# Another order of the work of a chunked state-space mixer on five engines

**Trace summary.** How to read it: one execution, slowest core, us unless ns; L and a number is a source line. 1 busy time by engine, 2 the same in 40 slices (tenths; PEclk the granted TensorE clock), 3 DMA queues, 4 the chain that set the end, 5 groups by cost and what they waited for, 6 DMA issues and landing times.

```text
span 1160.9 us, 25151 instructions
## 1 busy us (share of the span) xinstructions
PE 993.9 (86%) x8700; PEld 806.3 (69%) x8700; DVE 965.1 (83%) x1549; ACT 824.2 (71%) x1646; POOL 387.8 (33%) x349
## 2 busy tenths in 40 slices
PE   4953788866898989899998989898989898999995
PEld 2522566544787878778787878787878787787775
DVE  5849522258999999999999999999999999999982
ACT  4945121149688888888887878787888888878772
POOL 2201666210124243333343333333332434333331
PEclk9985899987899999999999999999999999999998
DMA  7968456534344454636363545454555445353541
GB/s 243 326 228 353 141 169 189 136 87 138 128 143 144 144 154 133 175 123 193 119 194 117 185 121 166 132 158 149 157 149 156 147 140 164 122 173 126 172 156 44
DMA packets 141155, 185.60 MB, mean 160 GB/s; under 512 B 19966, under 2 KB 101295, under 8 KB 139616
## 3 DMA queue, kind: packets, MB, share of 16 engines
q1 hardware_dynamic: 114752, 146.70, 37.0%
q0 software_dynamic: 15744, 26.23, 11.2%
q10 hardware_dynamic: 10528, 11.01, 2.8%
HBM read 75.99 MB, written 40.63 MB: 100 GB/s over the span
## 4 chain that ended last, share of the span: by engine, by line
issue 34%; DVE 19%; POOL 14%; PE 5%; ACT 5%; DMA 0%; POOLq 0%; DVEq 0%; SPq 0%; ACTq 0%
POOL state_in L1418 5%; POOL rms L1438 4%; DVE att L1332 3%; POOL plus_tile L1425 3%; POOL plus_tile L1431 2%; DVE prod L1315 2%; DVE prod L1314 2%; ACT L1126 2%; DVE conv L1245 2%; DVE g L1350 1%; PE ps L862 1%; DVE prod L1304 1%; DVE prod L1305 1%; DVE cown L1319 1%; DVE bup L1324 1%
## 5 line engine op out<-in xcount | busy, mean ns | idle before, releaser
L862 PE MATMUL ps<-xn_in,win 128*128 128x256 f32 x1152 | 285.6, 393 | 9.7 <-ACT conv L1058 3.8
L862 PEld LDWEIGHTS ps<-xn_in,win 128*128 128x128 f32 x1152 | 215.7, 195 | 47.2 <-issue 8.8
L1418 POOL TENSOR_TENSOR state_in<-state,cin_s 128x256 f32<-128x256 f32 x56 | 58.8, 1050 | 370.3 <-DVE state L1340 370.3
L1245 DVE SCALAR_TENSOR_TENSOR conv<-x_pre,col,conv 128x512 f32<-128x512 f32 x240 | 163.0, 744 | 10.0 <-ACT conv L1058 10.0
L984 PE MATMUL ps<-wout,g 128*128 128x256 f32 x512 | 126.2, 390 | 9.6 <-DVE g L1350 9.6
L984 PEld LDWEIGHTS ps<-wout,g 128*128 128x128 f32 x512 | 94.3, 192 | 23.9 <-DVE g L1350 11.6
L971 PE MATMUL ps<-att,x_tok 128*64 128x128 f32 x1024 | 72.5, 285 | 43.0 <-DVE att L1332 40.9
L1425 POOL DMA_INDIRECT plus_tile<-expert_d,slot_of x64 | 98.1, 1533 | 16.3 <-issue 15.7
L971 PEld LDWEIGHTS ps<-att,x_tok 128*64 128x64 f32 x1024 | 57.0, 140 | 59.9 <-issue 57.6
L531 POOL DMA_INDIRECT r_tiles<-xn_d,token_of x72 | 68.7, 954 | 84.0 <-POOLq L396 48.5
L1438 POOL TENSOR_TENSOR rms<-ms,cst 128x1 f32<-128x1 f32 x64 | 63.8, 996 | 95.4 <-ACT ms L1164 95.1
(11 more groups left out here) (169 smaller groups left out, 2283.3 us busy)
## 6 DMA issues: line engine op xcount, KB each, us to landing
cin_s<-cin SPq DMA_DIRECT2D x128, 129.0 KB
rep<-bc_d SPq DMA_DIRECT2D x128, 128.0 KB, 2.8
grow_s<-grow SPq DMA_DIRECT2D x128, 128.0 KB
cown_s<-cown SPq DMA_DIRECT2D x128, 128.0 KB, 2.1
bup_s<-bup SPq DMA_DIRECT2D x128, 128.0 KB, 2.0
expert_d<-r_tiles ACTq DMA_DIRECT2D x18, 512.0 KB
xn_d<-r_tokens SPq DMA_DIRECT2D x16, 512.0 KB, 4.6
xnT_d<-r_turned SPq DMA_DIRECT2D x4, 2048.0 KB, 24.0
```

What stands on the lines that cost most here:

```text
L862: last = nc.tensor.matmul(dst, win[:, kt, n * P:(n + 1) * P], xn_in[b][:, kt, :], start=(kt == 0), stop=(kt == KT - 1))
L1245: nc.vector.scalar_tensor_tensor(conv[:, ct, :], x_pre[:, ct, tap:tap + PT], c("conv_w", ct * D_CONV + tap), conv[:, ct, :], ALU.mult, ALU ...
L1418: nc.gpsimd.tensor_tensor(state_in[1 - ch][:, :, :], state[:, :, :], by.broadcast_to([P, PAIRS, HEADDIM]), ALU.mult).then_inc(s["statein"], 1)
```

**Timings so far.**

| | before |
|---|---|
| median of 3 runs | 1161.27 us |
| the profiled execution, its own time | 1162.82 us |
| its span | 1160.9 us |
| TensorE matmul busy | 993.9 us (86%) |
| VectorE busy | 965.1 us (83%) |
| ScalarE busy | 824.2 us (71%) |
| GpSimd busy | 387.8 us (33%) |
| granted TensorE clock, mean | 0.953 |

**Computes.**

```python
zxbcdt = x @ in_proj_w.T                      # z, xBC and dt
xBC = silu(conv_b + sum(xp[:, k:k + L] * conv_w[:, k] for k in range(4)))
theta = clip(theta_base + tanh(x @ theta_w1) @ theta_w2, -pi/2, pi/2)
lambda_eff = lambda_base + eta * theta ** 2
log_z = complex(-lambda_eff * dt, theta * dt)
# per chunk: causal scores between rotated B and rotated C, plus the state carried over
A = exp(cumlog[t] - cumlog[s]) where s <= t
S_total = exp(cumlog) * state + einsum(A * B, x * dt)
y = real(einsum(C, S_total)) + x_ssm * D
g = y * silu(z)
g = g * rsqrt(mean(g * g) + 1e-5) * norm_w
mixer = g @ out_proj_w.T
out = x + mixer + gate * expert[argmax](xn)
```

**Change tried.** No instruction is added or taken away, and no size or buffer is altered: the same steps are called in another order on all five engines. On VectorE `back_final(m, 0)` moves behind the second part of the later macro's convolution, `back_mask(m, 1)` ahead of `back_state(m, 0)` and of `front_cown`, `back_state(m, 1)` ahead of the last part of the convolution, and `front_phase` into the later half of the turn before. On ScalarE `front_exp` and `front_trig` change places, and `front_tok` and `back_seed` come between `back_square(m, 1)` and `back_ms(m, 1)`. The gathers and additions of GpSimd are spread over the turn. The parts ahead of the loops are adapted in the same way; of them only the lines that fall in the shown stretches stand here.

```diff
@@ -844,12 +844,12 @@
                 for m in range(MACROS):
                     load_hidden(m + 3)
                     load_xn(m + 4)
-                    load_dt(m + 3)
                     stack_grow(m + 1)
                     stack_cin(m + 1)
+                    load_dt(m + 3)
+                    stack_bup(m + 1)
                     bounce(m + 2)
                     stack_cown(m + 1)
-                    stack_bup(m + 1)
                     replicate(m + 2)
                     store(m, 0)
                     store(m, 1)
...
+                front_z_a(1)
+                back_scores(0, 0)
                 back_turn(0, 0)
-                back_scores(0, 0)
-                front_z_a(1)
-                front_z_b(1)
                 for m in range(MACROS):
+                    front_z_b(m + 1)
                     back_y(m, 0)
                     back_scores(m, 1)
+                    back_turn(m, 1)
                     back_update(m, 0)
-                    back_turn(m, 1)
                     front_x(m + 3, 0)
+                    front_x(m + 3, 1)
                     front_turn(m + 1, 0)
-                    front_x(m + 3, 1)
+                    front_x(m + 3, 2)
+                    front_x(m + 3, 3)
                     back_out(m, 0)
+                    front_x(m + 3, 4)
+                    front_theta(m + 3)
+                    back_square_sum(m, 0)
+                    back_y(m, 1)
+                    back_update(m, 1)
                     front_turn(m + 1, 1)
-                    front_x(m + 3, 2)
-                    back_square_sum(m, 0)
-                    front_x(m + 3, 3)
-                    back_y(m, 1)
-                    front_theta(m + 3)
-                    front_x(m + 3, 4)
-                    back_update(m, 1)
+                    front_z_a(m + 2)
                     back_out(m, 1)
-                    front_z_a(m + 2)
+                    back_turn(m + 1, 0)
                     back_square_sum(m, 1)
-                    back_turn(m + 1, 0)
                     back_scores(m + 1, 0)
-                    front_z_b(m + 2)
 
             def scalar_mixer(act):
                 @pair
...
+                front_lambda(2)
                 back_b(0, 0)
-                front_lambda(2)
-                front_z(1, 0)
-                front_z(1, 1)
+                front_bpart(1, 0)
                 front_bpart(1, 1)
+                front_round(2)
                 for m in range(MACROS):
-                    front_bpart(m + 1, 0)
+                    front_z(m + 1, 1)
+                    front_silu(m + 2)
+                    back_scale(m, 1)
                     back_b(m, 1)
-                    front_silu(m + 2)
+                    front_x(m + 3, 0)
+                    back_scale(m + 1, 0)
+                    front_x(m + 3, 1)
+                    back_seed(m, 1)
+                    back_square(m, 0)
+                    front_x(m + 3, 2)
                     front_tok(m + 1, 0)
-                    front_x(m + 3, 0)
-                    front_x(m + 3, 1)
-                    back_square(m, 0)
-                    front_round(m + 2)
-                    back_seed(m, 1)
+                    front_x(m + 3, 3)
+                    front_exp(m + 2)
+                    front_x(m + 3, 4)
                     back_ms(m, 0)
-                    front_x(m + 3, 2)
-                    front_x(m + 3, 3)
+                    front_trig(m + 2)
+                    back_square(m, 1)
                     front_tok(m + 1, 1)
-                    front_trig(m + 2)
-                    front_x(m + 3, 4)
-                    back_square(m, 1)
-                    front_exp(m + 2)
                     front_lambda(m + 3)
+                    back_seed(m + 1, 0)
                     back_ms(m, 1)
-                    back_scale(m + 1, 0)
                     back_b(m + 1, 0)
-                    back_seed(m + 1, 0)
                     front_z(m + 2, 0)
-                    back_scale(m + 1, 1)
-                    front_z(m + 2, 1)
+                    front_round(m + 3)
                     front_bpart(m + 2, 1)
+                    front_bpart(m + 2, 0)
 
             def vector_mixer(dve):
                 @pair
...
-                front_clip(2)
-                front_conv(2, 6, 10)
                 back_mask(0, 0)
                 front_conv(2, 10, 15)
+                front_phase(2)
                 for m in range(MACROS):
                     front_cin(m + 1)
                     back_gate(m, 0)
-                    front_phase(m + 2)
+                    front_lamdt(m + 2)
+                    front_frac(m + 2)
+                    front_decay(m + 2)
+                    front_bup(m + 1)
+                    back_mask(m, 1)
                     back_state(m, 0)
-                    back_mask(m, 1)
                     front_cown(m + 1)
-                    front_lamdt(m + 2)
                     front_conv(m + 3, 0, 6)
-                    front_frac(m + 2)
+                    front_conv(m + 3, 6, 10)
+                    front_clip(m + 3)
                     back_final(m, 0)
-                    front_bup(m + 1)
-                    front_conv(m + 3, 6, 10)
                     back_gate(m, 1)
-                    front_decay(m + 2)
-                    front_clip(m + 3)
+                    front_phase(m + 3)
+                    back_state(m, 1)
                     front_conv(m + 3, 10, 15)
-                    back_state(m, 1)
                     front_waves(m + 2)
                     back_final(m, 1)
                     back_mask(m + 1, 0)
...
@@ -1440,18 +1440,17 @@
                 nc.gpsimd.memset(zero_dec[:, :], 0.0).then_inc(m_ready, 1)
                 pool.wait_ge(m_ready, 3)
                 back_gather(0, 0)
-                back_gather(0, 1)
                 back_add_x(0, 0)
-                back_add_x(0, 1)
+                back_gather(1, 0)
                 for m in range(MACROS):
+                    back_gather(m, 1)
                     back_state(m, 0)
-                    back_gather(m + 1, 0)
-                    back_gather(m + 1, 1)
+                    back_add_x(m, 1)
                     back_rms(m, 0)
+                    back_add_x(m + 1, 0)
+                    back_gather(m + 2, 0)
                     back_state(m, 1)
                     back_rms(m, 1)
-                    back_add_x(m + 1, 0)
-                    back_add_x(m + 1, 1)
 
             with nc.Block() as block:
                 @block.sync
```

More of the change, by code:

```diff
@@ L829, in sync_mixer @@
                 load_dt(0)
+                load_dt(1)
                 load_hidden(0)
                 load_hidden(1)
-                load_dt(1)
                 load_hidden(2)
@@ L837, in sync_mixer @@
                 bounce(1)
+                stack_grow(0)
                 load_dt(2)
-                stack_grow(0)
                 stack_cin(0)
@@ L1175, in scalar_mixer @@
                 front_x(0, 0)
-                back_scale(0, 1)
                 front_x(0, 1)
@@ L1184, in scalar_mixer @@
                 front_silu(1)
+                front_round(0)
                 front_tok(0, 0)
-                front_round(0)
                 front_exp(0)
@@ L1189, in scalar_mixer @@
                 front_z(0, 1)
+                front_lambda(1)
                 front_tok(0, 1)
-                front_round(1)
                 back_seed(0, 0)
-                front_lambda(1)
-                front_trig(1)
                 front_bpart(0, 0)
@@ L1198, in scalar_mixer @@
                 front_x(2, 1)
+                front_round(1)
+                front_x(2, 2)
                 front_exp(1)
-                front_x(2, 2)
                 front_x(2, 3)
                 front_x(2, 4)
+                front_trig(1)
+                front_z(1, 0)
+                front_lambda(2)
                 back_b(0, 0)
-                front_lambda(2)
-                front_z(1, 0)
-                front_z(1, 1)
+                front_bpart(1, 0)
                 front_bpart(1, 1)
+                front_round(2)
                 for m in range(MACROS):
-                    front_bpart(m + 1, 0)
+                    front_z(m + 1, 1)
+                    front_silu(m + 2)
+                    back_scale(m, 1)
                     back_b(m, 1)
-                    front_silu(m + 2)
-                    front_tok(m + 1, 0)
-                    front_x(m + 3, 0)
-                    front_x(m + 3, 1)
-                    back_square(m, 0)
-                    front_round(m + 2)
-                    back_seed(m, 1)
+                    front_x(m + 3, 0)
[4 more added lines that the diff above has]
+                    front_x(m + 3, 2)
+                    front_tok(m + 1, 0)
+                    front_x(m + 3, 3)
+                    front_exp(m + 2)
+                    front_x(m + 3, 4)
                     back_ms(m, 0)
-                    front_x(m + 3, 2)
-                    front_x(m + 3, 3)
+                    front_trig(m + 2)
```

(25 more changed lines are left out.)

**Forecast.** The prediction took VectorE, 96% busy, to bound the mixer, with only its idle time able to go: 0.8 us less per pair of turns times 16 pairs, 13 us, so 1161 - 13 = 1148 us, range 1132 to 1166.

**After the run.** The kernel now needs 0.82% more time.

The changed kernel takes 1170.57 us (median of 10 runs, 1165.93 to 1175.69), the kernel before 1160.64 us in the runs beside it: ratio 1.0082, 95% interval 1.0062 to 1.0101. It is slower by 0.8%, and its runs lie further apart than those of before (1159.07 to 1163.21).

A forecast was written before the change was run, and what follows sets the result against it.

The forecast's parts named there:

- the forecast's gain of 0.8 us a pair: VectorE's idle time per pair of turns: 0.8 us less, times 16 pairs, 13 us off the kernel.
- VectorE bounds the mixer, and only its idle time can go: Mixer: VectorE busy 96%, its work stays; only waits can go, 38 us over 32 macros at most.
- the forecast's time: Whole kernel: 1148 us predicted, range 1132 to 1166.
- In turns with a convolution the wait ahead of the final of chunk 1 vanishes: Long turns, VectorE: state step over 3 us earlier, so the final step's 1.02 us late start should vanish.
- The wait for the state update: VectorE, 400 to 1130 us: 3.0 us of waiting, should vanish since state now follows mask and more.
- In turns without convolution that wait grows to about 1.5 us: Short turns, VectorE's final step: wait stays or grows to about 1.5 us, with ScalarE's list ahead about as long.
- TensorE's waiting is off VectorE's path while it keeps up: TensorE's 36.5 us of waiting for the mask does not delay VectorE while TensorE keeps up.
- The sum of 2.4 us idle a pair falling to 1.6: VectorE's idle time per pair of turns: 2.4 us becomes about 1.6 us, 13 us over 16 pairs.
- The strongest other way: Short turns: TensorE and ScalarE late for gate and final, 0.6 us more per pair, 1171 us; slower had chance 0.20.

**Why the prediction was wrong.**

A turn is one macro's pass through the loop; every second one has a convolution (a long turn) and the others have none (short turns). The times of turns are means of twelve of either kind in the middle of the span. The mask is VectorE's step on the scores of a chunk, the final its last step for a chunk.

The main cause of the measured 0.8%: in the short turns, VectorE came to the next mask 0.90 us (mean) before the scores were there, which it had not had to wait for in such turns of the kernel before. The scores need rotated C, copied into another layout through the DMA queue. The new order computes rotated C 2.6 us later in the turn (complete 14.35 us after the turn's first mask, mostly 11.7 before), and in these turns its copy also lands 2.4 us more slowly (4.5 us after the start of its last issue, 2.1 before), at about 21 us. Before, it had landed at about 16 us, 4 us ahead of the scores. With nothing moved but the replication of B and C for the next turn, from right behind the copy to behind the output store, the mask's wait was 0.09 us and the kernel took 1159.4 us instead of 1170.6.

The replication makes 0.8 us of the slower landing. For the rest the traces point at GpSimd's transfers, which the change had moved: with their queue at 50% of the DMA engines' time from the copy's first issue to 3 us after the start of its last, the copy took 3.7 to 4.5 us in five traces, at 31 to 34% 2.8 and 2.9 us, and at about 20% or less 2.1 us in the long turns of every kernel and the short ones of the kernel before. No run moved them alone, so this part is not shown by experiment.

A second cause is as large as half of the first: VectorE's work grew by 0.45 us a pair of turns. Against the forecast's gain of 0.8 us a pair, 0.36 us were lost; of these 1.16 us, 0.71 are idle time and 0.45 are work.

Point by point:

- VectorE bounds the mixer, and only its idle time can go. The bound held. The second half failed: VectorE's work grew from 52.95 to 53.40 us a pair of turns. The state steps had moved next to other neighbours, and GpSimd's state_in (the state times its decay, made after each state step) beside them now lengthens the first subtraction of rotated C (0.69 to 0.99 us in every turn) and the 15 taps of the convolution (744 to 761 ns each, in the long turns), while the first wave product of the short turns got 0.39 us shorter. With the replication moved and the state of chunk 1 ahead of the scans, the kernel took 1160.8 us; with the state of chunk 0 ahead of the mask as well, the subtraction took 0.69 us again and the kernel 1148.6. That this is the forecast's time is chance: it belongs to a kernel with three more moves.
- In turns with a convolution the wait ahead of the final of chunk 1 vanishes, since the state step comes earlier. Right: the idle time of a long turn went from 1.46 to 0.00 us. The wait for the state update went as well. Part of it the forecast had not seen: state_in in these turns now runs beside the convolution and takes 1.05 us, where it had run beside the products of the waves and taken 3.27.
- In turns without convolution that wait grows to about 1.5 us. The direction was right, 0.45 to 1.05 us. The reason was only partly so: I named ScalarE's order, but in ten of the twelve short turns the mean square was there 0.85 us before GpSimd was free of state_in, which took 3.26 us beside VectorE's three products of the waves and had taken 1.00 us in the short turns before. With the state step of chunk 1 alone put ahead of the scans it took 0.67 us and the final's wait was 0.60, but the kernel took 1172.4 us, since the mask still waited for the scores.
- TensorE's waiting is off VectorE's path while it keeps up. This is the step that failed. TensorE was as busy as before (92 to 93%), but it had to stand still for the copy of rotated C, and VectorE for TensorE. The forecast followed each engine's list and left the DMA queue out of the path from rotated C to the mask, so that it put this wait at nothing; it measured 0.90 us a short turn. Before, that path had slack: the scores started right behind TensorE's own column sum and transposes, and no short turn waited for the copy.
- The sum of 2.4 us idle a pair falling to 1.6. Measured: 2.10 falling to 2.01, with 0.45 us more work, so 0.36 us a pair lost where 0.8 were to be gained.
- The strongest other way, TensorE and ScalarE late for gate and final, 1171 us. The time was met by luck, the mechanism was not: the gate waited 0.07 us a short turn, the final waited longer mainly for GpSimd, and the list that was late was the DMA queue's.

What had looked like the best rival after the result was not it. ScalarE has a third table load in each turn, since the exponentials now stand between the silu and the sines. Each takes 1283 ns in the trace, and 31 of them are ScalarE's 39 us. The Trainium skill ("ScalarE: Activation LUTs", What ACT_TABLE_LOAD costs) gives the same 1283 ns for the load. With the old order of sines and exponentials put back alone, ScalarE was 37.5 us less busy and the kernel took 1172.5 us, 1.0069 times the kernel before where the changed kernel takes 1.0082: too close to be told apart.

Open: why the last turns and the end take 3.2 us longer in the changed kernel was not tried. Nor was it tried what GpSimd's transfers alone do to the copy, or the replication alone, as its move also brought the store ahead of it. The median of the changed kernel lies 2.3 us above its profiled execution, while that of the kernel before lies 2.2 us below its own, so the traces show 5.6 us of the measured 9.9. In that trace alone the mask's wait differs from 0.34 to 1.17 us between short turns, and the runs spread by 10 us; that the landing of the copy makes both is likely but only argued.

**What to carry to other kernels.**

When steps are moved between engines' lists, follow every path that leaves the engines: a result that is computed 2.6 us later can be hidden by the compute lists and still be late through a copy, and how fast the copy lands depends on what all other queues move at that time. Look for the slack of each copy before taking it, and keep bulky transfers without hurry away from it. Ask of each wait which others end next to it: the final's wait and the mask's lay in parallel, so shortening the first alone gained nothing. And an instruction's duration depends on its neighbours on the other engine, so a pure reordering can change the work of the fullest engine.

**What the runs showed of the hardware.**

GpSimd's state_in (128 x 256, two operands in SBUF, always the same work) took different times by what VectorE ran beside it: 0.61 to 0.62 us beside the mask, which reads PSUM; 0.67 beside the scans; 1.05 beside the convolution; 2.66 beside the products of rotated C; 3.26 beside the three products of the waves. In the short turns of the kernel before it took 1.00 us beside the waves, and there the first wave product took 1.64 us and not 1.22. GpSimd in a short turn of the changed kernel (start us, us, instruction, idle before):

```profile
751.71 2.66 POOL L1418 TENSOR_TENSOR state_in<-state,cin_s 128x256 f32<-128x256 f32 x1 [10.03 <-DVE state L1339]
...
759.53 3.26 POOL L1418 TENSOR_TENSOR state_in<-state,cin_s 128x256 f32<-128x256 f32 x1 [0.93 <-DVE state L1339]
762.76 0.57 POOL L1438 TENSOR_TENSOR rms<-ms,cst 128x1 f32<-128x1 f32 x1
```

The second state_in ends 0.48 us after the last of the wave products (762.31), so it seems to have waited for the whole row of them. Where it was quick beside work on SBUF, VectorE paid: the scans took 0.4 us a turn more, the convolution 0.3. Beside the products of rotated C both paid, VectorE 0.3 us at the first subtraction. The Trainium skill, "SBUF — State Buffer", section SBUF: two separate sides, says that VectorE and GpSimd share a port pair as an exclusive lock, which an instruction of VectorE with two SBUF inputs takes against a GpSimd instruction that reads SBUF, and the loser blocks. The traces agree in kind: beside work on SBUF at least one of the two was always longer, and only beside the PSUM reader was neither (the mask took 1.21 us with state_in beside it and without).

A copy of 4 x 128 KB landed 2.1 us after the start of its last issue (means of twelve turns) while GpSimd's queue took about 20% or less of the DMA engines' time, even with the four transfers of the replication issued right behind it; this is so in the long turns of the changed kernel. With GpSimd's queue at 50% it landed after 4.5 us with the replication right behind it and after 3.7 us with a store between.
